# First loads split around a small ScalarE copy, and two pairs of late products placed side by side

## The diff under test

SyncE waits, after the first part of the key weights, for a semaphore that a one-column copy on ScalarE raises; ScalarE makes that copy after the first part of the context, behind GpSimd's clearing of `kpT`, and waits for it itself. Only then do both issue the other three parts. On TensorE `queries(4)` now stands before `combine(0)`, so that `combine(0)` and `combine(1)` are neighbours, and `combine(5)` stands before `latent_scores(1)`, beside `combine(4)`. On ScalarE `query_lat(4)` goes ahead of `combined_high(0)`. VectorE's order is as it was.

```diff
+        s_first_sent = sem("s_first_sent")
...
         @block.sync
             for k in range(KC):
+                if k == 1:
+                    sp.wait_ge(s_first_sent, 1)
                 sp.dma_start(wst[:, 0, k, :], A["wkT"][:, k, :]).then_inc(s_wk[k], 16)
             sp.dma_start(wst[:, 1], A["wvT"]).then_inc(s_wv, 16)
...
         @block.scalar
             for k in range(KC):
+                if k == 1:
+                    act.wait_ge(s_zeroed, 1)
+                    act.copy(sdb[:, 0:1], kpT[:, 0, 0:1]).then_inc(s_first_sent, 1)
+                    act.wait_ge(s_first_sent, 1)
                 act.dma_start(raw[:, k, :], A["ctxT"][0][:, k, :]).then_inc(s_ctx[k], 16)
...
             query_lat(3)
+            query_lat(4)
             combined_high(0)
-            query_lat(4)
             combined_high(1)
...
             queries(3)
+            queries(4)
             combine(0)
-            queries(4)
             combine(1)
             latent_scores(0)
...
             combine(4)
+            combine(5)
             latent_scores(1)
-            combine(5)
             weighted(0)
```

## The computation

```python
# 8 batches of 32 tokens, width 512; a context of 512 tokens for each batch
x = x + xattn(layernorm(x), ctx, Wq, Wk, Wv, Wo)      # 16 heads, 4 key heads of 96
    # k = concat(ctx, latents) @ Wk.T ; v = concat(ctx, latents) @ Wv.T
x = x + mla(layernorm(x), wq_a, q_norm_w, wq_b, wkv_a, kv_norm_w, wkv_b, wo)
    # 32 heads: 128 + 64 (rotary) query, latent key and value of 64, causal softmax
    # out = attention output (32 heads x 128) @ wo.T
x = x + layernorm(x) @ weight.T + bias                # width 512
```

## Baseline

| what | value |
|---|---|
| median of three runs | 352.79 us (352.49 to 352.99) |
| the profiled execution: its time, its span | 352.46 us, 350.6 us |
| TensorE busy | 342.8 us (98%) |
| VectorE, ScalarE, GpSimd busy | 190.7, 129.8, 93.4 us |
| chain that ended last, TensorE's share | 89% |
| issue to landing, median: key weight parts, context parts, value weights | 5.6, 6.2, 8.7 us |
| TensorE starts the four parts of the first keys at | 6.09, 8.04, 10.08, 12.12 us |
| longest waits of TensorE after the first | 0.5 us each |

### Profiler output for the unedited kernel

One profiled execution on the slowest core, in us unless ns is written; L12 is line 12 of the kernel. 1 busy time (PEld: TensorE's weight loads), 2 busy tenths in 40 slices (PEclk: granted clock), 3 DMA queues, 4 the chain that ended last, 5 costly groups with the idle time before them and its releaser, 6 DMA issues.

```text
span 350.6 us, 6188 instructions
## 1 busy us (share of the span) xinstructions
PE 342.8 (98%) x2345; PEld 299.6 (85%) x2345; DVE 190.7 (54%) x417; ACT 129.8 (37%) x273; POOL 93.4 (27%) x79
## 2 busy tenths in 40 slices
PE   7999999999999999999999999999999999999995
PEld 6899988999999999999999989989877886646583
DVE  4964463435535435435335345246866876986646
ACT  3432314444224223233232346553325533452500
POOL 1454810470410510500600638480000000413000
PEclk9999999999999999999999999999999999999999
DMA  7996835954754254253253475998959400070001
GB/s 246 380 290 161 213 106 145 251 168 132 279 161 119 67 142 110 65 157 94 65 172 83 123 254 131 287 415 311 230 204 408 196 0 2 2 301 1 2 0 60
DMA packets 30488, 57.24 MB, mean 163 GB/s; under 512 B 11008, under 2 KB 14464, under 8 KB 29184
## 3 DMA queue, kind: packets, MB, share of 16 engines
q1 hardware_dynamic: 27920, 54.67, 50.4%
q10 hardware_dynamic: 2544, 2.25, 2.2%
HBM read 37.11 MB, written 4.06 MB: 117 GB/s over the span
## 4 chain that ended last, share of the span: by engine, by line
PE 89%; DVE 7%; ACT 1%; DMA 1%; issue 1%; DVEq 0%
PE ps L1214 62%; PE ps L1341 8%; PE ps L1379 4%; PE ps L1529 4%; PE ps L1353 2%; PE ps L1507 2%; DMA raw<-in_ctxT 1%; PE ps L1491 1%; PE ps L1492 1%; PE ps L1251 1%; DVE hl L909 1%; PE ps L1434 1%; PE ps L1252 1%; DVE kst L865 1%; DVE ocl L1131 1%; PE ps L1452 1%
## 5 line engine op out<-in xcount | busy, mean ns | idle before, releaser
L481 POOL TENSOR_TENSOR hl<-raw,hh 128x512 fp32r<-128x512 f32 x24 | 31.7, 1342 | 104.1 <-DVE hh L853 104.1
L661 ACT ACTIVATE pr<-ps,small 128x544 f32<-128x544 f32 x32 | 22.9, 715 | 86.6 <-DVE small L942 80.5
L942 DVE TENSOR_REDUCE small<-ps 128x1 f32<-128x544 f32 x32 | 23.2, 724 | 54.7 <-PE ps L1214 54.7
L1214 PE MATMUL ps<-wvh,hh 128*128 128x384 f32 x128 | 44.7, 349 | 0.3 <-ACT v L622 0.2
L1214 PE MATMUL ps<-wvl,hh 128*128 128x384 f32 x128 | 43.0, 336 | 0.0
L1214 PE MATMUL ps<-wvh,hl 128*128 128x384 f32 x128 | 43.0, 336 | 0.0
L1214 PE MATMUL ps<-hh,wkh 128*128 128x512 f32 x84 | 34.0, 405 | 0.3 <-DVE hl L909 0.3
L1341 PE MATMUL ps<-pt,v 128*96 128x128 f32 x256 | 33.2, 273 | 0.0
L1214 PE MATMUL ps<-hl,wkh 128*128 128x512 f32 x84 | 32.9, 391 | 0.0
L1214 PE MATMUL ps<-hh,wkl 128*128 128x512 f32 x84 | 32.8, 390 | 0.0
L1341 PEld LDWEIGHTS ps<-pt,v 128*96 128x96 f32 x256 | 29.7, 163 | 0.1
(11 more groups left out here) (209 smaller groups left out, 753.0 us busy)
## 6 DMA issues: line engine op xcount, KB each, us to landing
wo<-in_wob SPq DMA_DIRECT2D x4, 2048.0 KB, 8.4
raw<-in_ctxT SPq DMA_DIRECT2D x28, 256.0 KB, 4.1
kt<-kst SPq DMA_DIRECT2D x16, 384.0 KB, 3.9
kt<-kst SPq DMA_DIRECT2D x16, 256.0 KB, 3.7
wq<-in_wqT SPq DMA_DIRECT2D x3, 1024.0 KB, 14.1
woxr<-in_woxT SPq DMA_DIRECT2D x3, 1024.0 KB, 9.0
wqb<-in_wqbn SPq DMA_DIRECT2D x1, 3072.0 KB, 11.6
kt<-kst SPq DMA_DIRECT2D x16, 128.0 KB, 4.2
```

Of the source, the lines that this page charges most:

```text
L481: pool.tensor_tensor(hl[par][:, k, :], raw[:, k, :], hh[par][:, k, :], ALU.subtract).then_inc(s_ctx_low, 1)
L661: act.activation(probs(g, 0, KEYS).rearrange("p (a k) -> p a k", a=2), ps[:, sbank(g):sbank(g) + 2, 0:HALF], ACT.Exp, bias=nm[:, g:g + 1], ...
L942: dve.tensor_reduce(nm[:, g:g + 1], ps[:, sbank(g):sbank(g) + 2, 0:HALF], AX.XY, ALU.max, negate=True).then_inc(s_negmax, 1)
L1214: mm = pe.matmul(o, w, m, start=first and i == 0, stop=last and i == 2)
```

## A guess before measuring

TensorE, busy for 98% of the span, was taken to bound the kernel. The start at +0.5 us and the late part near -0.1 us, from 352.79 us before, gave 353.2 us as likeliest, between 352.3 and 354.3.

## Measured

Change in run time: +1.4%.

The changed kernel took 358.08 us (357.27 to 358.56, five runs) against 352.79 us before (352.49 to 352.99, by then five runs too): the ratio is 1.0141, with a 95% interval of 1.0119 to 1.0162. It is 5.3 us slower, where 353.2 us had been forecast and 354.3 us was the upper end of the range.

The account below looks back on a forecast made before the run.

Parts of the forecast that it names:

- their lateness is passed on: Fourth parts and value weights go out about 1.6 us later; GpSimd's split already made TensorE wait 0.17 us.
- the start: Kernel start, from TensorE's first parts to the value weights: held-back loads were to cost +0.5 us.
- the 0.3 us allowed: First part at the start: may gain some 0.3 us by loading without neighbours.
- ready at 8.0 at the earliest: Second part at the start: issued at 2.8 us, landed no sooner than 7.0, split at 8.0; TensorE wanted it at 8.04.
- The user that the forecast named: GpSimd's split of the value weights at the start, which had already made TensorE wait 0.17 us.
- The second issue: Other parts at the start: go out near 2.8 us, behind ScalarE's 1.28 us table load and the small copy.
- The late products: Late part, moved products: pairings save about 0.2 us each, perhaps 0.3 the first; masks give back 0.3; together near -0.1 us.
- the masks: Second pair, on VectorE, 1.25 us: reach into the sixth product's wait and delay the low rests, giving back about 0.3 us.

## Looking back

### Why the prediction was wrong

**The main cause of the 5.3 us.** ScalarE issues seven constants only behind the rounding of the fourth context part, and TensorE's first transposes wait for all seven. Holding back parts two to four made the fourth reach ScalarE at 12.1 us instead of 9.8; the bias, the last constant, went out at 14.9 instead of 12.6 us and landed at 25.3 instead of 21.0. TensorE was done with the work ahead of that wait at 23.05 us, stood still for 2.3 us and then ran with a granted clock of 0.50 until about 28.9 us. With the transposes of the changed kernel waiting for the identity matrix alone, the time fell from 358.08 to 353.81 us: this wait and its consequence are 4.3 of the 5.3 us. The converse holds: issuing only the bias later, near 19 us, in the kernel before made it 359.77 us with every context part on time.

**Why the bias landed so late.** Of the 4.3 us between 21.0 and 25.3 us, 2.3 us are its later issue and 2.0 us a longer time in flight, 10.4 instead of 8.4 us. In all three kernels whose parts two to four were held back to 2.7 us it was 10.4 to 10.6 us, and in the three that sent the parts at once or 0.3 us later, with the bias right behind the other constants, 8.4 to 8.6 us. Without these 2.0 us the bias would have landed near 23.3 us, and TensorE, itself 1.6 us later than before, would have waited for it some 0.3 us (an estimate from these times). What made the flight longer stays open.

**The sum as measured.** The bare wait is 2.4 us (356.19 - 353.81, the changed kernel with the wait filled with matmuls against the one without the wait), the slow clock 1.9 us (358.08 - 356.19), the late parts 1.2 us (353.81 - 352.57, the split without the long wait against the moved products alone), and the moved products -0.2 us (352.57 - 352.79; -0.4 us against the 353.00 of before on the same chip). These are medians of several sessions, in which before took 352.79 to 353.00 us. The intervals of the ratios behind them reach from 0.5 us to either side (identity matrix alone) to 1.1 us (filled wait), so the small terms are no better than that. The traces bear out the split of the 4.3 us: the idle stretch was 2.32 us, and the stretch from the transposes to the first matmul on the latents took 1.66 us more than before.

**The step that failed.** The prediction followed the lateness of the fourth part to one user, the split of the value weights on GpSimd, said that "their lateness is passed on", and put the start at +0.5 us. The wait for the constants had no term in that sum: it did not ask what else ScalarE's queue does behind the fourth part. In its place the runs showed this wait and the slow clock behind it, 4.3 us. The trace of before held the warning: the bias went out at 12.6 us, took 8.4 us and landed at 21.0, and the transposes began at 21.48. That wait had 0.5 us of slack and so stood in no list of waits. The warning gives the place and not the size: the longer flight of the bias, without which the wait would have been short, could not be read from the trace of before.

**The parts.** The first part gained more than the 0.3 us allowed: TensorE began 0.8 us earlier, at 5.31 us. TensorE started the second at 8.39 us, where the forecast had it ready at 8.0 at the earliest, and the fourth context part was 8.5 us in flight, where the kernel before has 7.6. Their cost of 1.2 us was put at 0.5 us: right in direction, too small. The user that the forecast named is real: with the transposes waiting for the identity matrix alone, TensorE waited 0.5 us in all for GpSimd's split, and 1.0 us for the second part. The second issue went out at 2.71 us, behind a table load of 1.28 us and a copy of 0.19 us, as forecast; the fourth part so went out 1.5 us later than before. The rest of its 2.3 us is the longer flight, which one execution with the moved products alone shows too (8.4 us), so that rest may be chance. With the rest sent from 1.5 us on, behind GpSimd's cleared zeros and without the copy, the kernel took 352.97 us. The fourth part then goes out only 0.3 us later than before the change, so this is nearly the split undone; it shows that the time hangs on the moment of the second issue, and that a short wait on the two queues costs nothing that can be seen by itself (0.9988 to 1.0015 of before, with the moved products in it).

**The clock.** No step of the forecast allowed for it. The time after the wait is not only shifted: until 28.9 us the matmuls start 0.32 us apart instead of 0.17. When the wait was filled with matmuls on zeros, and only 0.30 us of it was left idle, the transposes began just as late, at 25.29 us, and the clock stayed at 1.00. The Trainium skill ("TensorE: Matmul & The Clock Gate", Part 1) says that the throttled state is the default and that activity releases it; the trace agrees on the second, with 0.50 behind the idle stretch and 1.00 again once the matmuls had run on. On the first it is divided: the clock is listed as 1.00 from the start of the span, ahead of the first matmul at 1.53 us, but the ten records of matmuls on zeros there took 4.13 us, where the same ten put into the wait took 2.32 us.

**The late products.** Forecast at -0.1 us; alone they measured -0.2 to -0.4 us (352.57 against 352.79, or against the 353.00 of before on the same chip), and the masks did reach into the following product's wait, for 0.40 us, as forecast. This step was right and small.

### What to carry to other kernels

Before a load is held back, list all that its queue and its engine issue behind it, and for each of those who waits and with how much slack; a wait that never shows in the profile may be 0.5 us from showing. The time in flight read before the change need not hold after it: the bias took 2.0 us longer once the loads ahead of it had moved. One semaphore for seven loads makes the first user wait for the slowest of them: a matrix that is needed early deserves its own. A stall of TensorE can cost nearly twice its length, as it did here (2.4 us and another 1.9 us of slow clock).

### What the runs showed of the hardware beyond what was expected

Issuing the bias 1.9 us later (14.5 instead of 12.6 us) in the kernel before did not move its landing: 21.0 us in both, by one trace each. Issued at 19.1 us it landed at 26.6. The Trainium skill ("DMA: Bandwidth & Descriptors", Queues, rings and completion order) says that SyncE and ScalarE each own one ring on each of the same 16 DMA engines and no engine of their own; no run here tries one ring without the other. That the first of these landings was set by what stood ahead in the queues, and not by its issue, would fit, but is not shown. The constants landed 0.8 to 1.2 us apart in the kernel before. In the changed kernel the bias came 2.6 us behind the constant ahead of it (25.3 after 22.7) and was in flight for 10.4 us, at a time when key tiles were being moved by SyncE; whether that traffic made it slower was not tried.

Behind a stretch of 2.3 us without matmuls the granted clock was 0.50 from about 25.5 to 28.9 us, and with a stretch of 4.6 us (22.1 to 26.6 us) it was 0.50 from about 24.3 to 31.2 us, so already inside the stretch. With five matmuls on zeros in the stretch of 2.3 us it stayed at 1.00.
